# An attention and mixture-of-experts layer: the first head pair in the form of the others, and the second pair's maxima by negative identity

## The diff under test

The first pair takes the form of the others: both heads side by side and differences of key blocks. Its four two-head maxima replace eight one-head maxima. Maxima are taken off once, by four negative-identity matmuls per head, in the first pair and now in the second pair too, whose transpose, row and DMA go. The differences and low parts of the first pair's keys are made on POOL, ahead of the second pair's; the low part of the weights that POOL made first comes last. Two of the first sequence's value projections move ahead of the first subtraction of the maxima. Of the maxima looked ahead for, five fell in the first pair's places, five in the second's and four in the third's; now it is four, five and five. Projections and low parts of the first two pairs get new places, and two small low parts move from the start to the fourth pair.

```diff
-PE_FIRST = dict(proj_k=17, proj_q=20, proj_v=24, turn_max=18)
-ACT_FIRST = dict(k_in=11, w_hi=9, q_hi=14, v_hi=15)
-DVE_FIRST = dict(k_step=12, k_lo=14, q_lo=14, v=15, row=11)
-
-
-FIRST_MAX_AT = {2: (1, 0), 3: (1, 1), 4: (1, 2), 5: (1, 3), 7: (2, 0)}
-SECOND_MAX_AT = {0: (1, 1), 1: (1, 2), 3: (1, 3), 4: (2, 0), 6: (2, 1)}
-PE_FIRST_V = {9: 2, 10: 3}
-ACT_FIRST_V = {2: 1, 6: 2, 8: 3}
-DVE_FIRST_V = {2: 1, 6: 2, 8: 3}
+              ln_lo=0, diff=0, bias=0, small=10, gate_lo=2)
+
+PE_FIRST = dict(proj_k=5, proj_q=8, proj_v=24)
+ACT_FIRST = dict(k_in=4, q_hi=6, w_hi=9, v_hi=15)
+DVE_FIRST = dict(q_lo=8, k_step=9, k_lo=None, v=15)
+PE_SECOND = dict(turn_max=16, proj_v=20)
+ACT_SECOND = dict(v_hi=14)
+DVE_SECOND = dict(row=10, v=15)
+
+
+FIRST_MAX_AT = {0: (1, 0), 1: (1, 1), 2: (1, 2), 3: (1, 3)}
+SECOND_MAX_AT = {0: (1, 0), 1: (1, 1), 2: (1, 2), 3: (1, 3), 6: (2, 0)}
+THIRD_MAX_AT = {0: (1, 1), 1: (1, 2), 3: (1, 3), 4: (2, 0), 6: (2, 1)}
+DVE_FIRST_V = {1: (0, 1), 3: (2, 3)}
+DVE_SECOND_K_LO = 10
...
-        def first_max_bank(h, t):
-            return (ps_z if t < 2 else ps_s if h == 0 else ps_o)[:, t % 2, :]
-
+            return (ps_s, ps_o, ps_m)[x][:, which, :] if x < 3 else ps_m[:, 0, :]
+
+
+        def first_max_banks(t):
+            return (ps_z, ps_s, ps_o, ps_z)[t]
+
+        def places(table, x, first, second):
+            return table | (first if x == 0 else second if x == 1 else {})
...
-            pool_weights_lo(2)
+            def first_keys(x):
+                pool.wait_ge(S["k_in"], x + 1)
+                nc.gpsimd.tensor_tensor(blocks(x, NB, NB - 1), blocks(x, 0, NB - 1), blocks(x, 1, NB - 1),
+                                        ALU.subtract).then_inc(S["kstep_ok"], 1)
+                pool.wait_ge(S["kstep_ok"], x + 1)
+                nc.gpsimd.tensor_tensor(lows(x), blocks(x, NB - 1, NB), high(blocks(x, NB - 1, NB)), ALU.subtract).then_inc(S["klo_ok"], 1)
+
+            first_keys(0)
             pool.wait_ge(S["first_q"], 1)
             nc.gpsimd.tensor_copy(q_hi[:, 1, :], gl[:, 1, :]).then_inc(S["qhi_ok"], 1)
-            pool.wait_ge(S["k_in"], 2)
-            nc.gpsimd.tensor_tensor(blocks(1, NB, NB - 1), blocks(1, 0, NB - 1), blocks(1, 1, NB - 1),
-                                    ALU.subtract).then_inc(S["kstep_ok"], 1)
-            pool.wait_ge(S["kstep_ok"], 1)
-            pool.wait_ge(S["klo_ok"], 1)
-            nc.gpsimd.tensor_tensor(lows(1), blocks(1, NB - 1, NB), high(blocks(1, NB - 1, NB)), ALU.subtract).then_inc(S["klo_ok"], 1)
+            first_keys(1)
             pool.wait_ge(S["qhi_ok"], 2)
             pool.wait_ge(S["qlo_ok"], 1)
             nc.gpsimd.tensor_tensor(q_lo[:, 1, :], gl[:, 1, :], q_hi[:, 1, :], ALU.subtract).then_inc(S["qlo_ok"], 1)
+            pool_weights_lo(2)
...
+                dst = mx0[:, 1, :, t] if x == 1 else mx[:, x % 2, :, t]
+                nc.vector.tensor_reduce(dst, ps_z[:, :, :], AX.X, ALU.max).then_inc(S["max_ok"], 1)
 
             def max_row(x):
-                dve.wait_ge(S["mT"], x)
-                if x > 1:
-                    dve.wait_ge(S["mrow_in"], (x - 1) * 32)
+                dve.wait_ge(S["mT"], x - 1)
+                if x > 2:
+                    dve.wait_ge(S["mrow_in"], (x - 2) * 32)
                 nc.vector.tensor_scalar(mrow[:, :], ps_m[0:2 * NB, 1, 0:P], -1.0, None, ALU.mult).then_inc(S["mrow_ok"], 1)
 
-            def first_row_max(h, t):
-                dve.wait_ge(S["smax0"], h * NB + t + 1)
-                nc.vector.tensor_reduce(mx0[:, h, t:t + 1], first_max_bank(h, t), AX.X, ALU.max).then_inc(S["max0_ok"], 1)
+            def first_row_max(t):
+                dve.wait_ge(S["smax0"], t + 1)
+                nc.vector.tensor_reduce(mx0[:, 0, :, t], first_max_banks(t)[:, :, :], AX.X, ALU.max).then_inc(S["max0_ok"], 1)
...
-            keys_lo(0)
             queries_lo(0)
 
-            for h in range(2):
-                for t in range(NB):
-                    first_row_max(h, t)
-            v_lo(0, 0)
-            dve.wait_ge(S["bv_ok"], 1)
-            nc.vector.tensor_tensor(bv_lo[:, :], b_col[:, 2 * PAIRS:3 * PAIRS], bv_hi[:, :], ALU.subtract).then_inc(S["bv_ok"], 1)
-            dve.wait_ge(S["rw_ok"], 1)
-            nc.vector.tensor_tensor(rw_lo[:, :], rw32[:, :], rw_hi[:, :], ALU.subtract).then_inc(S["rw_ok"], 1)
+            for t in range(NB):
+                first_row_max(t)
+
+            def small_lows():
+                dve.wait_ge(S["bv_ok"], 1)
+                nc.vector.tensor_tensor(bv_lo[:, :], b_col[:, 2 * PAIRS:3 * PAIRS], bv_hi[:, :], ALU.subtract).then_inc(S["bv_ok"], 1)
+                dve.wait_ge(S["rw_ok"], 1)
+                nc.vector.tensor_tensor(rw_lo[:, :], rw32[:, :], rw_hi[:, :], ALU.subtract).then_inc(S["rw_ok"], 1)
...
-                return mm(ps_s[:, (kc if x == 0 else h) % 2, :], keys[rows, :], queries[rows, x % 3, :],
+                return mm(ps_s[:, h, :], keys[rows, :], queries[rows, x % 3, :],
                           start=start, stop=False, skip_group_check=True)
 
 
-            def first_unit(h, kc):
-                n = h * NB + kc
-                if n >= 2:
-                    pe.wait_ge(S["exp_ok"], n - 1)
+            def less_maxima(x, h):
+                for t in range(NB):
+                    ins = mm(ps_s[:, h, t * P:(t + 1) * P], mx0[:, x, h, t:t + 1].broadcast_to([P, P]), neg[:, :],
+                             start=False, stop=False, skip_group_check=True)
+                ins.then_inc(S["scores"], 1)
+
+
+            def both_heads(x, kc):
+                if x == kc == 0:
+                    pe.wait_ge(S["max0_ok"], 2)
                 else:
-                    pe.wait_ge(S["max0_ok"], 3 + n)
-                if n == 0:
-                    pe.wait_ge(S["klo_ok"], 1)
-                    pe.wait_ge(S["qlo_ok"], 1)
-                k_high, k_low = stationary(0, kc)
-                product(0, h, kc, k_high, q_hi, True)
-                product(0, h, kc, k_low, q_hi, False)
-                product(0, h, kc, k_high, q_lo, False)
-                less_first_maxima(h, ps_s[:, kc % 2, :]).then_inc(S["scores"], 1)
-
-
-            def both_heads(x, kc):
-                pe.wait_ge(S["exp_ok"], x * 8 + 2 * kc)
+                    pe.wait_ge(S["exp_ok"], x * 8 + 2 * kc)
                 if kc == 0:
                     pe.wait_ge(S["klo_ok"], x + 1)
                     pe.wait_ge(S["qlo_ok"], x + 1)
@@ -894,8 +899,16 @@
                     ins = product(x, h, kc, k_high, q_lo, False)
                     if kc > 0:
                         ins.then_inc(S["scores"], 1)
-                if kc == 0:
-                    pe.wait_ge(S["mrow_in"], x * 32)
+                if kc == 0 and x < 2:
+                    if x == 0:
+                        pe.wait_ge(S["max0_ok"], 3)
+                        project_v(0, 2)
+                        project_v(0, 3)
+                    pe.wait_ge(*((S["max0_ok"], NB) if x == 0 else (S["max_ok"], NB)))
+                    for h in range(2):
+                        less_maxima(x, h)
+                elif kc == 0:
+                    pe.wait_ge(S["mrow_in"], (x - 1) * 32)
                     for h in range(2):
...
-            def first_scores(h, t):
-                rows = slice(h * DH, (h + 1) * DH)
-                mm(first_max_bank(h, t), q_hi[rows, 0, t * P:(t + 1) * P], high(blocks(0, 0, NB))[rows, :],
-                   start=True, stop=True).then_inc(S["smax0"], 1)
-
-            def less_first_maxima(h, dst):
-                pe.wait_ge(S["max0_ok"], (h + 1) * NB)
-                for t in range(NB):
-                    ins = mm(dst[:, t * P:(t + 1) * P], mx0[:, h, t:t + 1].broadcast_to([P, P]), neg[:, :],
-                             start=False, stop=(t == NB - 1), skip_group_check=True)
-                return ins
+            def first_scores(t):
+                for h in range(2):
+                    rows = slice(h * DH, (h + 1) * DH)
+                    ins = mm(first_max_banks(t)[:, h, :], q_hi[rows, 0, t * P:(t + 1) * P], high(blocks(0, 0, NB))[rows, :],
+                             start=True, stop=True)
+                ins.then_inc(S["smax0"], 1)
 
             pe.wait_ge(S["k_in"], 1)
             pe.wait_ge(S["qhi_ok"], 1)
-            for t in range(NB):
-                if t == 3:
-                    pe.wait_ge(S["qlo_ok"], 1)
-                first_scores(0, t)
+            first_scores(0)
+            pe.wait_ge(S["qlo_ok"], 1)
+            first_scores(1)
             project_v(0, 0)
             project_v(0, 1)
-            for t in range(2):
-                pe.wait_ge(S["max0_ok"], t + 1)
-                first_scores(1, t)
+            pe.wait_ge(S["k_in"], 2)
+            pe.wait_ge(S["first_q"], 1)
+            first_scores(2)
+            pe.wait_ge(S["max0_ok"], 1)
+            first_scores(3)
...
-                    if step == 0 and x == 0:
-                        first_unit(*unit(0, s))
-                    elif step == 0 and s % 2 == 0:
```

(133 more changed lines are left out.)

## The program it belongs to

```python
def _L0_attn_ref(y, Wq, bq, Wk, bk, Wv, bv, Wo, bo):   # 16 heads of 64; y is (16, 512, 128)
    q = (jnp.einsum('bnd,ed->bne', y, Wq) + bq).reshape(b_s, n, H, D_K).transpose(0, 2, 1, 3)
    k = (jnp.einsum('bnd,ed->bne', y, Wk) + bk).reshape(b_s, n, H, D_K).transpose(0, 2, 1, 3)
    v = (jnp.einsum('bnd,ed->bne', y, Wv) + bv).reshape(b_s, n, H, D_V).transpose(0, 2, 1, 3)
    att = jax.nn.softmax(jnp.einsum('bhqd,bhkd->bhqk', q, k) * scale, axis=-1)
    out = jnp.einsum('bhqk,bhkd->bhqd', att, v).transpose(0, 2, 1, 3).reshape(b_s, n, H * D_V)
    return jnp.einsum('bne,de->bnd', out, Wo) + bo
x = x + _L0_attn_ref(_layernorm(x), ...)
x = x + _L0_ffn_ref(_layernorm(x), ...)   # 2 shared and 16 routed experts (top 4), GELU
```

## The kernel as it stood

| quantity | before |
| --- | --- |
| median of 3 runs | 241.82 us |
| the profiled execution | 241.38 us, span 239.4 us (cores 237.7 to 239.4) |
| PE busy | 222.5 us, 93% |
| DVE busy | 184.8 us, 77% |
| ACT busy | 139.2 us, 58% |
| POOL busy | 177.4 us, 74% |
| two-head maximum on DVE, L585, 60 of them | 1217 ns each |
| value low part on DVE, L579 | 0.68 us each |
| difference of key blocks on POOL, L308 | 0.99 us |
| low part of key blocks on POOL, L312 | 1.04 us |
| TensorE clock granted, mean | 0.991 |

### Profiler output for the unedited kernel

One profiled execution on the slowest core, in us unless ns is written; L12 is line 12 of the kernel. 1 busy time (PEld: TensorE's weight loads), 2 busy tenths in 40 slices (PEclk: granted clock), 3 DMA queues, 4 the chain that ended last, 5 costly groups with the idle time before them and its releaser, 6 DMA issues.

```text
span 239.4 us, 6407 instructions; the slowest of 8 cores (237.7 to 239.4 us)
## 1 busy us (share of the span) xinstructions
PE 222.5 (93%) x2605; PEld 120.1 (50%) x2605; DVE 184.8 (77%) x317; ACT 139.2 (58%) x251; POOL 177.4 (74%) x179
## 2 busy tenths in 40 slices
PE   8899997999999999999999899999998987999794
PEld 2333443655556565656655455565554555444341
DVE  4599485999899798979888998999897344357453
ACT  2765464766877476667646655875544565249330
POOL 5378554989898789879899988787778683275471
PEclk9999999999999999999999999999999999799999
DMA  6820010101101000000000000000000000000011
GB/s 130 257 99 3 8 39 2 49 5 42 37 10 47 3 22 3 3 1 3 3 0 4 3 0 3 0 3 4 0 3 3 0 3 3 0 1 0 0 47 45
DMA packets 4349, 5.31 MB, mean 22 GB/s; under 512 B 864, under 2 KB 2528, under 8 KB 4320
## 3 DMA queue, kind: packets, MB, share of 16 engines
q1 hardware_dynamic: 3760, 4.75, 7.2%
q10 hardware_dynamic: 560, 0.15, 0.3%
HBM read 4.35 MB, written 0.52 MB: 20 GB/s over the span
## 4 chain that ended last, share of the span: by engine, by line
PE 70%; DVE 21%; ACT 4%; issue 3%; DVEq 0%; ACTq 0%
PE ps_s L863 15%; DVE mx L585 7%; PE ps_o L855 6%; PE ps_o L856 5%; PE ps_o L857 5%; PE ps_m L784 5%; PE ps_z L824 4%; PE ps_m L788 4%; PE ps_m L785 4%; PE ps_m L906 3%; PE ps_o L954 3%; DVE mx L595 2%; DVE k_lo L568 2%; PE ps_s L788 2%; PE ps_s L784 2%
## 5 line engine op out<-in xcount | busy, mean ns | idle before, releaser
L332 POOL TENSOR_TENSOR p_lo<-p 128x512 bf16<-128x512 f32 x126 | 133.8, 1085 | 31.1 <-ACT p L440 31.0
L440 ACT ACTIVATE p<-ps_s 128x512 f32<-128x512 f32 x128 | 70.1, 594 | 60.4 <-PE ps_s L863 34.9
L585 DVE TENSOR_REDUCE mx<-ps_z 128x2 f32<-128x1024 f32 x60 | 73.0, 1217 | 9.1 <-PE ps_z L824 8.8
L855 PE MATMUL ps_o<-vt,p 128*128 128x65 bf16 x512 | 56.5, 193 | 0.4 <-DVE o_sb L606 0.2
L856 PE MATMUL ps_o<-vt,p 128*128 128x64 bf16 x512 | 56.4, 195 | 0.0
L855 PEld LDWEIGHTS ps_o<-vt,p 128*128 128x128 bf16 x512 | 47.5, 97 | 16.9 <-issue 6.1
L857 PE MATMUL ps_o<-vt,p_lo 128*128 128x65 bf16 x512 | 56.0, 192 | 0.0
L856 PEld LDWEIGHTS ps_o<-vt,p 128*128 128x128 bf16 x512 | 47.7, 97 | 5.7
L857 PEld LDWEIGHTS ps_o<-vt,p_lo 128*128 128x128 bf16 x512 | 47.8, 99 | 0.0
L863 PE MATMUL ps_s<-q_hi,kt 64*128 64x512 bf16 x128 | 26.5, 387 | 1.1 <-ACT p L440 0.7
L863 PE MATMUL ps_s<-q_lo,kt 64*128 64x512 bf16 x128 | 25.8, 376 | 0.0
(11 more groups left out here) (170 smaller groups left out, 380.3 us busy)
## 6 DMA issues: line engine op xcount, KB each, us to landing
w<-w SPq DMA_DIRECT2D x12, 256.0 KB, 5.3
x1T<-yT SPq DMA_DIRECT2D x1, 512.0 KB, 9.2
outT<-o_st SPq DMA_DIRECT2D x4, 128.0 KB, 1.8
mrows<-mrow SPq DMA_DIRECT2D x30, 1.0 KB
y_tok<-y SPq DMA_DIRECT2D x1, 256.0 KB, 9.5
y_tok<-y ACTq DMA_DIRECT2D x1, 128.0 KB, 2.5
y_tok<-y SPq DMA_DIRECT2D x1, 128.0 KB, 2.8
w<-w SPq DMA_DIRECT2D x1, 128.0 KB, 2.2
```

Source lines behind the costliest of these rows:

```text
L332: nc.gpsimd.tensor_tensor(p_lo[:, h, kc, :], p32[:, h, kc, :], p_hi(h, kc), ALU.subtract).then_inc(S["plo_ok"], 1)
L440: act.activation(p32[:, h, kc, :], ps_s[:, s % 2, :], ACT.Exp, scale=SCALE).then_inc(S["exp_ok"], 1)
L585: nc.vector.tensor_reduce(mx[:, x % 2, :, t], ps_z[:, :, :], AX.X, ALU.max).then_inc(S["max_ok"], 1)
L855: mm(d, ph, vh, start=(kc == 0 and t == 0), stop=False, skip_group_check=True)
```

## On the chip

Run time went up by 1.0%.

The new kernel took 243.79 us (median of 4 runs, 242.70 to 244.99) against 241.52 us for the kernel before in the same comparison: a ratio of 1.0102, 95% interval 1.0061 to 1.0144. It is about 1% slower; 239.2 us had been forecast.

The account below looks back on a forecast made before the run. A loop between PE and DVE was taken to bound the first three pairs; 5 us off PE, less 2.3 us of late start and idle taking freed room, gave about 2.6 us: 239.2 us, range 236.8 to 241.5.

Parts of the forecast that it names:

- The work saved on PE: First and second pair: products 6.0 to 3.0 us, taking off maxima 1.3 us less, first scores 1.0 less; some 5 us.
- The late first exponential: Start of the first pair: all four two-head maxima come before it, so it starts near 18.2 us, 2.3 us later.
- The first pair's end about a microsecond earlier: First pair: the PE-DVE loop stays, with more DVE work ahead, so its last unit comes only about a microsecond earlier.
- Two to three microseconds gained in the second pair: Second pair: fewer stalls, since its own maxima are done before it begins; 2 to 3 us gained.
- The third pair pays back about 1 us: Third pair: a fifth maximum on DVE loses about 1 us.
- All of it reaches the end: First three pairs: work or waits saved there reach the end almost whole, as PE never stops from 60 us on.
- The strongest way to the other side: Late start and POOL work keep the loop slow, crowded third pair loses more: 243.2 us; slower by over 0.5% given 0.08.
- The rival in the chain of waits: Third pair: its row of maxima comes too late through 2.45 us of DMA; sent earlier, up to 1.6 us faster.

## Review

### Why the prediction was wrong

**The main cause.** DVE finds the softmax maxima of a pair while PE works on the pairs ahead of it. The change moved one of the fourth pair's maxima from the second pair's last half to the third pair, so that three two-head maxima instead of two stood on DVE in the first half of the third pair. That alone made the kernel slower: the same shift made in the kernel before, and nothing else, gave 244.41 us against 241.55, ratio 1.0138 (1.0102 to 1.0173). With the one maximum moved back in the new kernel the time was 241.33 us, ratio 0.9997 (0.9974 to 1.0020), 2.46 us less. The price of that maximum at the end is thus 2.5 to 2.9 us, not its 1.22 us on DVE. The third pair's way from its first to its third key block grew from 5.88 to 9.58 us; with the maximum moved back it took 6.58 us, and with the low part of the third pair's keys put back into the first pair as well 5.88 us again. In the new kernel PE waited there 1.20 us for key differences that stood behind two maxima, DVE then 2.09 us for PE's value products, and PE again 1.55 us for the last maximum. That it is the order of these waits and not the total of DVE's work is borne out by putting 1.24 us of statistics behind the key differences, with all work as it was: the way was then 8.74 us instead of 9.58.

The same waits (2.09 us on DVE, 1.48 us on PE) stood in the kernel before in the second pair, which had three maxima ahead of its row and took 8.54 us from its first to its third key block. In the second pair the change also put PE's transpose of the maxima behind the third key block (place 16 instead of 12), and no wait for a maximum is left ahead of that block; in the third pair it stayed at 12. No run moved it there.

**The work saved on PE: right in its terms, too large in the total.** Some 5 us were forecast: 3.0 for the products of scores, 1.3 for taking off maxima, 1.0 for the first scores. By the busy time of each group alone 3.2, 1.9 and 0.9 us went. But these groups overlap on PE, and in all it is busy 3.0 us less, 217.9 instead of 220.9, on cores at a granted clock of 1.000; the 222.5 us of the page of before were taken at 0.991.

**The late first exponential: right.** It was forecast 2.3 us later, near 18.2 us, for all four two-head maxima must be done first. It started at 18.45 us, 2.51 us later.

**The first pair's end about a microsecond earlier: right, too small by 0.7 us.** The second pair's first products started 1.68 us earlier.

**Two to three microseconds gained in the second pair: this step failed.** From its first key block to the third pair's first it took 13.99 us instead of 13.47, 0.52 more. At its third key block the new kernel is 2.94 us ahead, at the start of the third pair 1.16. Most of the first figure is the place of a wait: in the kernel before PE waited 1.48 us for the last maximum of the third pair just ahead of the third block, and the new one waits 1.2 us, for the normalised output that follows the same maximum on DVE, just behind it. That maximum itself ends 1.19 us earlier. The second pair did not get shorter, for all four maxima of the third pair now lie in its first half where three had been, and it got the low part of the third pair's keys too (1.66 us). With the fourth pair's maximum moved back and that low part put back into the first pair, where DVE idled 2.9 us, the kernel took 240.15 us, ratio 0.9968 (0.9940 to 0.9996), and kept a lead of 0.94 us through the third pair. With the maximum moved back alone it took 241.33 us. So without the two things that the change put later on DVE the rest of it is worth 0.8 us (by the ratio) to 1.2 us (by the medians), not 2.6.

**The third pair pays back about 1 us: this step failed too, by its size, and it is what made the kernel slower.** It counted a fifth maximum at about its own duration, 1 us for 1.22. What it had to count was the mutual waits that one more maximum ahead of the pair's middle sets off. Measured were 3.70 us more from the first to the third block. By landmarks the forecast was 1 gained, 2 to 3 gained, 1 paid, so 2 to 3 us gained. As measured at the same landmarks it is 1.68 gained, 0.52 lost, 3.70 lost: 2.54 us lost, against 2.3 us in the times. The two failed steps are of about one size, 3.0 us (2.5 gained forecast, 0.52 lost) and 2.7 us (1 and 3.70).

**All of it reaches the end: right.** "From 60 us on PE never stops" was read from 60 to 72 us, and from 72 to 150 us PE idles 1.4 us; still the fourth pair started 2.54 us late and the median core ended 2.5 us late.

**The strongest way to the other side** had been put at 243.2 us, with the third pair crowded on DVE; that is nearly what happened, but its other half, the late start and the added work on POOL, had no part: the first pair ended 1.68 us early in spite of both. That this side came true for the half that it had named is no proof of its number, which was not added up.

**The rival in the chain of waits.** The chain of the new kernel runs through the DMA of the row of maxima, 0.71 us of issue and 2.45 us to land. The Trainium skill ("SBUF — State Buffer", section "The DMA setup-cost knee") gives a transfer a roughly fixed cost of some 2 us whatever its size; the 2.45 us for this row of 1 KB agrees. Still the row cost little: made 1.2 us earlier, by putting the low part of the third pair's keys behind it, it gave 243.23 us, ratio 1.0070 (1.0055 to 1.0085), not told apart from the new kernel's 1.0102 (1.0061 to 1.0144). In the trace the third pair's way to its third block was 0.42 us shorter; PE's wait for the row had been only 0.25 us.

### What to carry to other kernels

Where two in-order engines feed each other, do not price one more operation by its duration alone (here 1.22 us cost 2.5 to 2.9): read, for the half pair in which it lands, what waits for it and what that holds up. Moving work to a later stage needs a look at that later stage in the trace; here the loss was in a stretch that the prediction had given 1 us without a row of it. Look also for a place of the kernel before where the new order already stands: its second pair had it, 2.66 us slower to the third block than the third. A lead measured at one landmark may be only the place of a wait, so take it at several, and follow it to where both kernels run alike.

### What the runs showed that was not expected

The low part of the third pair's keys took 0.68 us on DVE in the kernel before and 1.66 us in the new one, the same operation on the same shapes. Timelines of both, DVE and POOL; first the new kernel:

```profile
39.52 1.66 DVE L574 TENSOR_TENSOR k_lo<-kt 128x512 bf16<-128x512 f32 x1
...
39.47 1.16 POOL L306 TENSOR_TENSOR w_lo<-w,w_hi 128x512 bf16<-128x512 f32 x1
```

then the kernel before, where POOL is idle from 29.61 to 30.66 us:

```profile
30.06 0.68 DVE L568 TENSOR_TENSOR k_lo<-kt 128x512 bf16<-128x512 f32 x1
...
30.66 1.04 POOL L332 TENSOR_TENSOR p_lo<-p 128x512 bf16<-128x512 f32 x1 [1.06 <-ACT p L440]
```

In the new kernel POOL had begun 0.05 us earlier and ended at 40.63 us; from there to the end of the DVE operation, at 41.18, is 0.55 us. The Trainium skill ("SBUF — State Buffer", section "Who interferes with whom") says that a DVE instruction with two inputs in SBUF and a GpSimd instruction that reads SBUF contend for a shared port, and that it is an exclusive lock. The rows agree: DVE's time is POOL's rest, 1.11 us, and then 0.55 us. When the row of maxima was put ahead of it, the operation began 0.42 us behind POOL's instead of 0.05, and was shorter by as much:

```profile
40.10 1.28 DVE L574 TENSOR_TENSOR k_lo<-kt 128x512 bf16<-128x512 f32 x1
...
39.68 1.16 POOL L306 TENSOR_TENSOR w_lo<-w,w_hi 128x512 bf16<-128x512 f32 x1
```

It ended 0.54 us after POOL's. Moved into the first pair it again met a POOL operation, took 1.58 us and ended 0.55 us after it, but there it cost nothing. So that DVE's end follows POOL's end is shown at three distances; that the port is the reason is not tested, as no run took POOL's operation away.
